# Row sums as a column of the matmul, and one matmul chain two tiles ahead of the other

## The chip, the cores and the metric

The kernel runs on one core of a Trainium2 chip. The metric is the device time of that core in microseconds. Before the change the median of three runs is 1004.01 us (1003.26 to 1006.96). The profiled execution took 1004.53 us, its profile spans 1002.7 us.

Names: PE is the matmul engine TensorE and PEld its load of stationary operands; DVE is VectorE, ACT ScalarE, POOL GpSimd, SP the engine that only issues DMAs here. SBUF and PSUM are the on-chip memories (PSUM has eight banks of 128x512 fp32).

## The reference

4096 nodes with 256 features, and an adjacency matrix `adj` of zeros and ones (4096x4096, fp32).

```
deg = max(row sum of adj, 1)
layer 0: y = relu(((adj + I) @ x / deg + x) @ W0 + b0);  x1 = layernorm(x + y)
layer 1: h = x1 @ Wsa;  s_left, s_right = h @ a_left, h @ a_right
         e = where(adj, exp(-leaky_relu(s_left[:,None] + s_right[None,:], 0.01)), 0)
         x_a = (e / (row sum of e + 1e-5)) @ h
         x_b = adj @ (x1 @ Wg) + bg
         gates a, b = sigmoid([adj @ x1, x1] @ Wa.T + ba), the same with Wb, bb
         out = layernorm(x1 + sigmoid(a * x_a + b * x_b))
```

Layernorm has no scale or shift, so the 256 features of a row of x1 add up to zero.

## The kernel before

Values that need more precision than one fp32r matmul gives are split into a high and a low part (hi, lo), and the products hi·hi, lo·hi, hi·lo are added in PSUM.

**Layer 0** goes over 32 row tiles of 128 nodes. ACT turns fp32 adjacency into bytes (`to_bytes`, L555), PE transposes the packed words in two halves (`turn`, L1092, four transposes each), ACT copies them to SBUF (`copy_words`, L561), DVE makes floats of them in four units (`to_float`, L769), and PE multiplies them with X, 8 matmuls of 128x512 a unit (`sum_unit`, L1103). `tile` in PE's program (L1130) puts these in order: turn half 0 of tile m, units 0 and 1 of tile m-1 (between them two transposes of tile m-2, L1111), turn half 1 of tile m, units 2 and 3, then the product with W0 of tile m-2 (L1119, L1122). x1 goes to DRAM as a hi and a lo part of 256 columns each.

**Layer 1** goes over eight blocks of 512 target nodes, and in a block over 32 steps k, one for each tile of 128 source nodes. In step k

- ACT makes `af` from the adjacency bytes (L651), the exponential `e1x` in PSUM bank 6 (L655, it waits until DVE has read the one before), and `ehi` from the `em` of step k-1 (L664);
- DVE makes `em` from `e1x` and `af` (L893) and `elo` of step k-1 (L902);
- POOL adds `em` to a running sum `acc` (L512 to L519), for the row sums of e;
- PE does the four A matmuls into banks 2 and 3 (L1193, L1194: x1 hi and lo times `af`), then the six E matmuls into banks 0 and 1 (L1204, L1205 with `ehi`, L1208 with `elo`). The x1 tiles are the stationary operand; SP brings them in groups of four tiles into two slots (`xs_in`).

`af`, `em`, `ehi` and `elo` have four slots each, so ACT makes the `af` of step k when PE is past the A matmuls of step k-4. Steps count on through the blocks, so ACT and DVE work up to four steps ahead of PE, across the block boundary too.

**The block boundary.** Ahead of step 31 PE has `row_sums` (L1217): it waits until POOL has added the last `em`, then turns `acc` into row sums with four matmuls of one column (the profile records eight). After step 31 the sums in banks 0 to 3 are taken out as hi and lo parts: `high_parts` on ACT (L697 for A, L703 for E), `low_parts` on DVE (L911), both ahead of their own step 3 of the next block (`AHEAD - 1`). PE's first A and first E matmul of the next block into each bank wait for this (`s_ol`). At steps 2, 8, 14 and 20 of the next block PE multiplies 128 of the 512 nodes by Wsa and Wg (`weights`, L1232, 12 matmuls of 256 or 258 columns), and DVE, ACT and POOL finish them (L922 to L985) some steps later. The last block is finished after the loop.

The first block of layer 1 runs while the last tiles of layer 0 are finished: DVE, ACT and POOL have their work between the steps.

## Time and profile before

| | |
|---|---|
| median of 3 runs | 1004.01 us |
| profiled execution | 1004.53 us, span 1002.7 us |
| PE busy | 950.5 us (95%) |
| DVE busy | 864.0 us (86%) |
| ACT busy | 691.0 us (69%) |
| POOL busy | 499.8 us (50%) |

Busy time is an average over stages with different limits. Matmuls overlap in the pipeline, so a stretch in which PE is busy throughout may still hold waits shorter than a matmul; the distance from one matmul's start to the next one's start tells more. A wait of some engine matters only if PE, or whatever sets the end, then waits for it.

### The profile page before, as it was taken

The numbers are of one execution on the slowest core, as the hardware profiler recorded it, in microseconds if no ns is written. First come the engines' busy times: TensorE is split into PE (matmuls) and PEld (weight loads), VectorE is DVE, ScalarE is ACT, GpSimd is POOL, SyncE is SP. The second block draws the span as 40 slices with busy tenths as digits, with TensorE's granted clock in tenths as the row PEclk, the third lists the DMA queues.
The fourth block names the chain that finished last, engine by engine and source line by source line (L and its number), as shares of the span: only waits on it lengthen the run. The fifth ranks groups of instructions, "written<-read, shape, count | busy, mean of one in ns | idle before, by whom it ended". The sixth has DMA issues, their size and how long they took to land. (4 is left out here: it accounts for less than half of the span.)

```text
span 1002.7 us, 18364 instructions
## 1 busy us (share of the span) xinstructions
PE 950.5 (95%) x4490; PEld 782.4 (78%) x4490; DVE 864.0 (86%) x1702; ACT 691.0 (69%) x1266; POOL 499.8 (50%) x547
## 2 busy tenths in 40 slices
PE   4889999999999989999999999999999999999993
PEld 3668888888888768888788788788878878878873
DVE  5488888888888978799799889979979989997986
ACT  6767666666663658776767777777777777777751
POOL 1233233223322657565656656656656665656661
PEclk9999999999999999999999999999999999999997
DMA  9999989888873344543344333333323334232421
GB/s 334 320 346 301 362 259 282 267 278 268 271 220 121 105 147 185 200 137 119 141 166 148 110 117 123 112 137 109 138 99 132 114 111 140 102 141 107 146 67 49
DMA packets 54042, 176.37 MB, mean 176 GB/s; under 512 B 6354, under 2 KB 20466, under 8 KB 45170
## 3 DMA queue, kind: packets, MB, share of 16 engines
q1 hardware_dynamic: 54002, 175.94, 52.2%
q8 instruction: 12, 0.20, 0.1%
q14 instruction: 28, 0.23, 0.1%
HBM read 159.12 MB, written 16.79 MB: 175 GB/s over the span
## 5 line engine op out<-in xcount | busy, mean ns | idle before, releaser
L519 POOL TENSOR_TENSOR acc<-acc,em 128x512 f32<-128x512 f32 x184 | 271.6, 1476 | 182.6 <-DVE w L956 82.4
L1103 PE MATMUL bank<-X,af 128*128 128x512 f32 x1024 | 261.0, 404 | 5.6 <-DVE X L744 4.8
L902 DVE TENSOR_TENSOR elo<-em,ehi 128x512 fp32r<-128x512 f32 x256 | 260.7, 1019 | 0.0
L893 DVE SCALAR_TENSOR_TENSOR em<-bank,qsr,af 128x512 f32<-128x512 f32 x256 | 190.6, 744 | 56.5 <-ACT bank L655 53.6
L1103 PEld LDWEIGHTS bank<-X,af 128*128 128x128 f32 x1024 | 187.9, 191 | 43.4 <-issue 5.6
L655 ACT ACTIVATE bank<-slB,nsr 128x512 f32 (+1 forms) x256 | 175.1, 684 | 53.8 <-DVE em L893 51.6
L651 ACT ACTIVATE af<-adjw 128x512 fp32r (+1 forms) x256 | 161.0, 629 | 65.6 <-PE bank L1194 61.5
L1193 PE MATMUL bank<-af,xs 128*128 128x512 f32 x512 | 202.2, 395 | 2.6 <-DVE otA_lo L911 2.6
L1204 PE MATMUL bank<-ehi,xs 128*128 128x512 f32 x512 | 201.7, 394 | 3.0 <-ACT ehi L664 2.6
L1205 PE MATMUL bank<-ehi,xs 128*128 128x512 f32 x512 | 200.7, 392 | 0.0
L1194 PE MATMUL bank<-af,xs 128*128 128x512 f32 x512 | 200.2, 391 | 0.0
L1208 PE MATMUL bank<-elo,xs 128*128 128x512 f32 x512 | 160.1, 394 | 1.9 <-DVE elo L902 1.8
L664 ACT CAST ehi<-em 128x512 fp32r<-128x512 f32 x256 | 155.1, 606 | 0.5 <-DVE em L893 0.5
L555 ACT ACTIVATE rowb<-raw 128x1024 uint8<-128x1024 f32 x128 | 135.1, 1057 | 14.8 <-DMA raw<-in_adj_dram 14.2
L484 POOL TENSOR_TENSOR vare<-mv,consts 128x1 f32<-128x1 f32 x64 | 24.8, 387 | 198.1 <-DVE mv L811 177.5
L1204 PEld LDWEIGHTS bank<-ehi,xs 128*128 128x128 f32 x512 | 96.5, 188 | 27.9 <-DVE otE_lo L911 3.5
L769 DVE TENSOR_SCALAR af<-adjw 128x1024 fp32r (+1 forms) x128 | 88.1, 693 | 34.2 <-PE bank L1103 16.0
L1193 PEld LDWEIGHTS bank<-af,xs 128*128 128x128 f32 x512 | 96.5, 188 | 24.8 <-DVE otA_lo L911 5.8
L1208 PEld LDWEIGHTS bank<-elo,xs 128*128 128x128 f32 x512 | 95.7, 189 | 25.5 <-DVE elo L902 6.0
L1205 PEld LDWEIGHTS bank<-ehi,xs 128*128 128x128 f32 x512 | 96.6, 189 | 19.9
L1194 PEld LDWEIGHTS bank<-af,xs 128*128 128x128 f32 x512 | 96.6, 189 | 18.6
L514 POOL TENSOR_TENSOR acc_first<-acc_first,em 128x512 f32<-128x512 f32 x48 | 78.1, 1628 | 44.6 <-DVE em L893 42.0
(97 smaller groups left out, 1044.4 us busy)
## 6 DMA issues: line engine op xcount, KB each, us to landing
raw<-in_adj_dram SPq DMA_DIRECT2D x128, 512.0 KB, 5.1
xs<-x_parts SPq DMA_DIRECT2D x64, 1024.0 KB, 4.8
x_parts<-x1p SPq DMA_DIRECT2D x32, 256.0 KB, 5.7
xe<-x_parts SPq DMA_DIRECT2D x32, 256.0 KB, 3.6
X_in<-in_x_dram SPq DMA_DIRECT2D x8, 512.0 KB, 8.7
xres<-in_x_dram SPq DMA_DIRECT2D x32, 128.0 KB, 4.0
adj_spill<-adjw SPq DMA_DIRECT2D x2, 2048.0 KB, 8.5
adjw<-adj_spill SPq DMA_DIRECT2D x2, 2048.0 KB, 9.7
```

The lines of the kernel that those rows point to most:

```text
L519: pool.tensor_tensor(acc[:, :], acc[:, :], em[:, k % EM_SLOTS, :], ALU.add).then_inc(s_rs, 1)
L651: act.activation(af[:, k % AF_SLOTS, :], chunk, ACT.Copy, bias=-ZERO).then_inc(s_af, 1)
L655: act.activation(e1x[:, :], sl, ACT.Exp, bias=nsr[:, T * PACK + b:T * PACK + b + 1], scale=SLOPE - 1.0).then_inc(s_e1, 1)
L664: act.copy(ehi[:, (k - 1) % EH_SLOTS, :], em[:, (k - 1) % EM_SLOTS, :]).then_inc(s_ehi, 1)
L893: dve.scalar_tensor_tensor(out=em[:, k % EM_SLOTS, :], in0=e1x[:, :], scalar=qsr[:, col:col + 1], in1=af[:, k % AF_SLOTS, :].bitcast(F32), ...
L902: dve.tensor_tensor(elo[:, (k - 1) % EH_SLOTS, :], em[:, (k - 1) % EM_SLOTS, :], ehi[:, (k - 1) % EH_SLOTS, :].bitcast(F32), ALU.subtract) ...
L1103: ins = pe.matmul(bank[i][:, :], af0[:, unit, j * P:(j + 1) * P], X[:, unit * JU + j, :], start=(unit == 0 and j == 0), stop=(unit == UNIT ...
L1193: pe.matmul(accA[c][:, :], hi[c], a, start=start, stop=False, skip_group_check=True)
L1194: ins = pe.matmul(accA[c][:, :], lo[c], a, start=False, stop=stop, skip_group_check=True)
L1204: pe.matmul(accE[c][:, :], hi[c], eh, start=start, stop=False, skip_group_check=True)
L1205: pe.matmul(accE[c][:, :], lo[c], eh, start=False, stop=False, skip_group_check=True)
L1208: ins = pe.matmul(accE[c][:, :], hi[c], el, start=False, stop=stop, skip_group_check=True)
```

## The change

**A column of ones.** The hi part of x1 in DRAM gets a 257th column of ones, the lo part a 257th column of zeros (`DR = D + 1`). PE's second stationary chunk takes columns 129 to 256 instead of 128 to 255 (`source`): feature 128 is left out, and the ones take its place, so that the last row of the second E bank is the row sum of e. As the features add up to zero, feature 128 is minus the sum of the others; that is put into the weights: POOL subtracts row 128 of Wsa and of Wg from all their rows, and Wsa gets a column that hands the row sum on (`s_wd`). The E product with the weights now has 258 columns, and DVE adds the epsilon to its column 256 for each tile (`logits`). POOL's sums, `row_sums` on PE and `sums` on DVE are gone. The weights come by 17 DMAs instead of 5.

**Two steps ahead.** PE's A matmuls of step k+2 stand ahead of the E matmuls of step k, and at a block's start three A steps stand ahead of the first E step. ACT makes `af` two steps further ahead (`floats`). The A banks are taken out ahead of step 1 on ACT and DVE, the E banks ahead of step 3 as before. The x1 tiles come two at a time, into four slots.

**Banks.** `e1x` alternates between banks 6 and 7 in all blocks but the first. The products of the weights are in banks 4 and 5; in the last block each of the four has banks of its own.

**Order in layer 0.** Both halves of a tile are turned ahead of the four units.

```diff
@@ constants and layout
-XS_SLOTS = 2
+XS_SLOTS = 4
+HALF = 2
+LEAD = 2
-FIRST_SUMS = 8
+AHEAD_A = 1
+DROPPED = P
...
+    DR = D + 1
-        x1p = keep("x1p", [P, 2, 2 * D], F32R)
+        x1p = keep("x1p", [P, 2, 2 * DR], F32R)
-        xs, _, at = sb("xs", [P, XS_SLOTS, PACK, 2 * D], F32R, at=a_raw)
+        xs, _, at = sb("xs", [P, XS_SLOTS, HALF, 2 * DR], F32R, at=a_raw)
-        acc, _, at = sb("acc", [P, CHUNK], F32, at=at)
-        acc_first, _, at = sb("acc_first", [P, CHUNK], F32, at=at)
...
-        e1x = bank[6]
-        qE, qA = [bank[4][:, 0:D], bank[4][:, D:2 * D]], [bank[5], bank[7]]
-        qE_last = [bank[4][:, 0:D], bank[6][:, 0:D]]
-        den_ps = bank[7]
-        DEN = D + 4
+        e1x = bank[6:8]
+        qE, qA = [bank[4]] * TPB, [bank[5]] * TPB
+        qE_last, qA_last = [bank[4], bank[6], bank[2], bank[0]], [bank[5], bank[7], bank[3], bank[1]]
 
...
+            def xs_half(n, h):
+
+                after(sp, s_step, HALF * (n - XS_SLOTS + 1))
+                past(sp)
+                T, i = group_of(h * HALF // PACK), h % XS_SLOTS
+                b = h * HALF % PACK
+                sp.dma_start(flat(xs[:, i, :, :]).bitcast(F32), x1_dram[T * PACK * P:(T + 1) * PACK * P, :]
+                             .rearrange("(p b) d -> p (b d)", b=PACK)[:, b * 2 * DR:(b + HALF) * 2 * DR])\
+                    .then_inc(s_xs[i], 16)
+
             def xs_in(n, s):
-
-                after(sp, s_step, PACK * (n - XS_SLOTS + 1))
-                past(sp)
-                T, i = group_of(s), s % XS_SLOTS
-                sp.dma_start(flat(xs[:, i, :, :]).bitcast(F32), x1_dram[T * PACK * P:(T + 1) * PACK * P, :]
-                             .rearrange("(p b) d -> p (b d)", b=PACK)).then_inc(s_xs[i], 16)
...
-            sp.dma_start(Wsa_sb[:, :, :], Wsa.rearrange("(c p) n -> p c n", p=P)).then_inc(s_w3, 16)
-            sp.dma_start(Wg_sb[:, :, 0:D], Wg.rearrange("(c p) n -> p c n", p=P)).then_inc(s_w3, 16)
+            kept = ((0, P, 0, 0), (0, P - 1, 1, DROPPED + 1), (P - 1, P, 1, DROPPED))
+            for p0, p1, c, d in kept:
+                sp.dma_start(Wsa_sb[p0:p1, c, 0:D], Wsa[d:d + p1 - p0, :]).then_inc(s_w3, 16)
+                sp.dma_start(Wg_sb[p0:p1, c, 0:D], Wg[d:d + p1 - p0, :]).then_inc(s_w3, 16)
+                for a, v in enumerate((Wa, Wb)):
+                    sp.dma_start(Wg_sb[p0:p1, c, D + a:D + a + 1],
+                                 v[0:1, d:d + p1 - p0].rearrange("o (p b) -> (o p) b", b=1),
+                                 allow_slow_non_contiguous=True).then_inc(s_w3, 16)
+            for a, W in enumerate((Wsa, Wg)):
+                sp.dma_start(Wrow[:, a, 0:D], on_all(W[DROPPED:DROPPED + 1, :])).then_inc(s_w3, 16)
             for a, v in enumerate((Wa, Wb)):
-                sp.dma_start(Wg_sb[:, :, D + a:D + a + 1], v[0:1, 0:D].rearrange("o (c p) -> p c o", p=P),
-                             allow_slow_non_contiguous=True).then_inc(s_w3, 16)
+                sp.dma_start(Wrow[:, 1, D + a:D + a + 1], on_all(v[:, DROPPED:DROPPED + 1])).then_inc(s_w3, 16)
...
+            pool.memset(x1p[:, :, D:DR].bitcast(F32), 1.0).then_inc(s_const, 1)
+            pool.memset(x1p[:, :, 2 * DR - 1:2 * DR].bitcast(F32), 0.0).then_inc(s_const, 1)
...
-            def sum_step(n, k):
...
+            for m in (NT + 1, NT + 2):
+                tile(m, m - NT)
+            pool.wait_ge(s_w3, 16 * 17)
+            for whole, row, n in ((Wsa_sb, 0, D), (Wg_sb, 1, DG)):
+                for c in range(KC):
+                    pool.tensor_tensor(whole[:, c, 0:n], whole[:, c, 0:n], Wrow[:, row, 0:n], ALU.subtract)\
+                        .then_inc(s_wd, 1)
+            pool.memset(Wsa_sb[:, 0, D:DG], 0.0).then_inc(s_wd, 1)
+            pool.memset(Wsa_sb[:, 1, DR:DG], 0.0).then_inc(s_wd, 1)
+            pool.tensor_copy(Wsa_sb[:, 1, D:DR], ident[:, P - 1:P]).then_inc(s_wd, 1)
...
-            def step(n, sl, slot, k):
+            def floats(n, slot, k):
 
                 T, b = group_of(k // PACK), k % PACK
                 after(act, s_afu, n - AF_SLOTS + 1)
                 chunk = adjw[:, bass.ds(slot, 1), T:T + 1, :].bitcast(U8)\
                     .rearrange("p a g (i b) -> p (a g i) b", b=PACK)[:, :, b]
                 act.activation(af[:, k % AF_SLOTS, :], chunk, ACT.Copy, bias=-ZERO).then_inc(s_af, 1)
-                after(act, s_em, n)
+
+            def step(n, sl, slot, k, first=False):
+
+                T, b = group_of(k // PACK), k % PACK
+                if k == 0:
+                    for lead in range(LEAD):
+                        floats(n + lead, slot, lead)
+                if k + LEAD < NT:
+                    floats(n + LEAD, slot, k + LEAD)
+                after(act, s_em, n if first else n - 1)
                 if not isinstance(n, int):
                     past(act)
-                act.activation(e1x[:, :], sl, ACT.Exp, bias=nsr[:, T * PACK + b:T * PACK + b + 1],
-                               scale=SLOPE - 1.0).then_inc(s_e1, 1)
+                act.activation(e1x[0 if first else k % 2][:, :], sl, ACT.Exp,
+                               bias=nsr[:, T * PACK + b:T * PACK + b + 1], scale=SLOPE - 1.0).then_inc(s_e1, 1)
...
                 n0 = p * NT + NT
                 for k in range(NT):
+                    if k == AHEAD_A:
+                        high_A(p)
                     if k == AHEAD - 1:
-                        high_parts(p)
+                        high_E(p)
...
             act.wait_ge(s_slB[1], 16)
-            act.wait_ge(s_w3, 16 * 5)
+            act.wait_ge(s_wd, 7)
+            act.wait_ge(s_em, NT)
...
-            def sums(count):
-                dve.wait_ge(s_denp, count + 1)
-                after(dve, s_w1, count * TPB)
-                dve.tensor_tensor(den_sb[:, :], den_ps[:, DEN:DEN + TPB],
-                                  epsrow[:, bass.ds(count * TPB, TPB)], ALU.add).then_inc(s_den, 1)
-
-            def logits(nt, i):
+            def low_A(count):
+                low_parts(count, 0, accA, otA_hi, otA_lo)
+
+            def low_E(count):
+                low_parts(count, KC, accE, otE_hi, otE_lo)
+
+            def logits(nt, t, qE=qE, qA=qA):
+                i = t % 2
                 dve.wait_ge(s_q, nt + 1)
-                dve.tensor_tensor(lg[:, i, :], qA[i][:, D:DG],
+                dve.tensor_tensor(lg[:, i, :], qA[t][:, D:DG],
                                   gatex[:, bass.ds(nt, 1), :].rearrange("p a b -> p (a b)"), ALU.add)\
                     .then_inc(s_lg, 1)
...
+                    if k == AHEAD_A:
+                        low_A(p)
                     if k == AHEAD - 1:
-                        low_parts(p)
+                        low_E(p)
                     step(n0 + k, k)
-                    if k == AHEAD + 1:
-                        sums(p)
...
-                for h in range(2):
-                    if there(m):
+                if there(m):
+                    for h in range(2):
                         turn(m, i, h)
-                    for unit in (2 * h, 2 * h + 1):
-                        if there(m - 1):
-                            sum_unit(m - 1, (i - 1) % 2, unit)
-                        if unit == 0 and there(m - 2):
-                            turn_pooled(m - 2, i)
+                for unit in range(UNITS):
+                    if there(m - 1):
+                        sum_unit(m - 1, (i - 1) % 2, unit)
+                    if unit == 0 and there(m - 2):
+                        turn_pooled(m - 2, i)
                 if there(m - 2):
...
+            def source(k):
+
+                tile = xs[:, k // HALF % XS_SLOTS, k % HALF, :]
+                return ([tile[:, c * (P + 1):c * (P + 1) + P] for c in range(KC)],
...
-            def row_sums(count):
-                pe.wait_ge(s_rs, (count + 1) * NT)
-                after(pe, s_qr, count * TPB)
-                for t in range(TPB):
-                    ins = pe.matmul(den_ps[:, DEN + t:DEN + t + 1], acc[:, t * P:(t + 1) * P], consts[:, 3:4],
-                                    start=True, stop=True, skip_group_check=True)
-                ins.then_inc(s_denp, 1)
-
-            def weights(p, nt, t, q=qE):
-                i = t % 2
+            def step(n, k, landed, p):
+
+                if k == 0:
+                    for lead in range(LEAD):
+                        step_A(n + lead, lead, landed(lead), p)
+                if k + LEAD < NT:
+                    step_A(n + LEAD, k + LEAD, landed(k + LEAD), p)
+                step_E(n, k, p)```

PE in the loop of layer 0, one tile, before:

```order
L1092 MATMUL bank<-ident,rowb 128x128 x4
L1097 REGISTER_ALU
L250 REGISTER_ALU
L1103 MATMUL bank<-X,af_74 128x512 x8
L1108 REGISTER_ALU
L1111 MATMUL bank<-ident,pl 128x128 x2
L1103 MATMUL bank<-X,af_74 128x512 x8
L1088 REGISTER_ALU
L1092 MATMUL bank<-ident,rowb 128x128 x4
L1097 REGISTER_ALU
L1103 MATMUL bank<-X,af_74 128x512 x16
```

and after:

```order
L1099 MATMUL bank<-ident,rowb 128x128 x4
L1095 REGISTER_ALU
L1099 MATMUL bank<-ident,rowb 128x128 x4
L1104 REGISTER_ALU
L251 REGISTER_ALU
L1110 MATMUL bank<-X,af_74 128x512 x8
L1115 REGISTER_ALU
L1118 MATMUL bank<-ident,pl 128x128 x2
L1110 MATMUL bank<-X,af_74 128x512 x8
L1104 REGISTER_ALU
L1110 MATMUL bank<-X,af_74 128x512 x16
```

The second four transposes have moved ahead of the 32 matmuls.

PE at a block's end, from the last E matmuls of step 30 on, before:

```order
L1208 MATMUL bank<-elo,xs 128x512 x2
L1217 MATMUL bank<-consts,acc 128x1 x4
L1193 MATMUL bank<-af,xs 128x512
L1194 MATMUL bank<-af,xs 128x512
L1193 MATMUL bank<-af,xs 128x512
L1194 MATMUL bank<-af,xs 128x512
L1204 MATMUL bank<-ehi,xs 128x512
L1205 MATMUL bank<-ehi,xs 128x512
L1204 MATMUL bank<-ehi,xs 128x512
L1205 MATMUL bank<-ehi,xs 128x512
L1208 MATMUL bank<-elo,xs 128x512 x2
```

and after, from the last E matmuls of step 29 on:

```order
L1223 MATMUL bank<-elo,xs 128x512 x2
L1219 MATMUL bank<-ehi,xs 128x512
L1220 MATMUL bank<-ehi,xs 128x512
L1219 MATMUL bank<-ehi,xs 128x512
L1220 MATMUL bank<-ehi,xs 128x512
L1223 MATMUL bank<-elo,xs 128x512 x2
L1219 MATMUL bank<-ehi,xs 128x512
L1220 MATMUL bank<-ehi,xs 128x512
L1219 MATMUL bank<-ehi,xs 128x512
L1220 MATMUL bank<-ehi,xs 128x512
L1223 MATMUL bank<-elo,xs 128x512 x2
```

The matmuls on `acc` are gone, and the last two E steps follow each other with no A step between them.

ACT at the start of a block, with the semaphores that each waits for; before, from step 2 on (`s_afu` counts A steps that PE has done, `s_sum` and `s_step` its last A and E matmuls of a block):

```order
L651 ACTIVATE af<-adjw 128x512
L250 REGISTER_ALU
L655 ACTIVATE bank<-slB,nsr 128x512 [waits s_em]
L664 CAST ehi<-em 128x512 [waits s_step,s_em]
L250 REGISTER_ALU
L694 ISA [waits s_q]
L697 CAST otA_hi<-bank 128x512 [waits s_sum]
L696 REGISTER_ALU
L697 CAST otA_hi<-bank 128x512 [waits s_afu]
L700 REGISTER_ALU
L703 CAST otE_hi<-bank 128x512 [waits s_sum]
L703 CAST otE_hi<-bank 128x512 [waits s_step]
```

and after, from the end of step 1 on:

```order
L664 CAST ehi<-em 128x512 [waits s_step,s_em]
L642 ISA [waits s_afu]
L642 ACTIVATE af<-adjw 128x512
L655 ACTIVATE bank<-slB,nsr 128x512 [waits s_em]
L662 REGISTER_ALU
L664 CAST ehi<-em 128x512 [waits s_step,s_em]
L703 REGISTER_ALU
L706 CAST otE_hi<-bank 128x512 [waits s_sum]
L706 CAST otE_hi<-bank 128x512 [waits s_step]
```

The copies of the A banks are no longer here (they stand ahead of step 1), and the `af` ahead of the E copies is now that of step 4, which waits for PE's first A step of the new block.

## Rows read from the trace of the kernel before

**Rows 1.** The page: busy us, share of the span, instructions of each engine.

```profile
PE 950.5 (95%) x4490; PEld 782.4 (78%) x4490; DVE 864.0 (86%) x1702; ACT 691.0 (69%) x1266; POOL 499.8 (50%) x547
```

**Rows 2.** Timeline of PE, block 4: start us, length us, instruction.

```profile
657.06 0.28 PE L1232 MATMUL bank<-Wsa_sb_hi,otE_hi 128*128 128x256 f32 x1
...
660.82 0.39 PE L1193 MATMUL bank<-af,xs 128*128 128x512 f32 x1
...
663.09 0.39 PE L1193 MATMUL bank<-af,xs 128*128 128x512 f32 x1
```

**Rows 3.** Timeline of PE at the ends of blocks 3 and 4; in brackets idle time and releaser.

```profile
645.60 1.05 PE L1217 MATMUL bank<-consts,acc 128*128 128x1 f32 x8 [1.12 <-POOL acc L519]
646.50 0.48 PE L1193 MATMUL bank<-af,xs 128*128 128x512 f32 x1
...
728.86 0.48 PE L1193 MATMUL bank<-af,xs 128*128 128x512 f32 x1
```

**Rows 4.** Groups by line, 403 to 975 us: busy, mean ns, idle before.

```profile
L519 POOL TENSOR_TENSOR acc<-acc,em 128x512 f32<-128x512 f32 x161 | 234.9, 1459 | 166.1 <-DVE w L956 82.4 <-DVE mv L979 66.3 <-DVE res L985 10.4
L902 DVE TENSOR_TENSOR elo<-em,ehi 128x512 fp32r<-128x512 f32 x222 | 233.6, 1052 | 0.0
...
L1208 PEld LDWEIGHTS bank<-elo,xs 128*128 128x128 f32 x446 | 83.8, 189 | 19.1 <-DVE elo L902 1.8
```

**Rows 5.** Timeline of ACT, then DVE, start of block 4.

```profile
648.88 1.08 ACT L703 CAST otE_hi<-bank 128x512 fp32r<-128x512 f32 x2
...
655.98 0.63 ACT L651 ACTIVATE af<-adjw 128x512 fp32r x1 [0.51 <-PE bank L1194]
656.52 0.68 ACT L655 ACTIVATE bank<-slB,nsr 128x512 f32 x1
657.13 0.60 ACT L664 CAST ehi<-em 128x512 fp32r<-128x512 f32 x1
...
650.14 1.28 DVE L911 TENSOR_TENSOR otE_lo<-bank,otE_hi 128x512 fp32r<-128x512 f32 x2
...
657.23 0.75 DVE L893 SCALAR_TENSOR_TENSOR em<-bank,qsr,af 128x512 f32<-128x512 f32 x1 [0.85 <-ACT bank L655]
657.89 0.68 DVE L902 TENSOR_TENSOR elo<-em,ehi 128x512 fp32r<-128x512 f32 x1
```

**Rows 6.** Timeline of PE, block 4, the A matmul that released ACT.

```profile
655.48 0.39 PE L1194 MATMUL bank<-af,xs 128*128 128x512 f32 x1
```

**Rows 7.** Timeline of PE, the first block, and of DVE there.

```profile
343.73 0.50 PE L1208 MATMUL bank<-elo,xs 128*128 128x512 f32 x1 [1.16 <-DVE elo L902]
...
361.19 0.74 PE L1208 MATMUL bank<-elo,xs 128*128 128x512 f32 x2 [0.60 <-DVE elo L902]
...
375.24 0.50 PE L1204 MATMUL bank<-ehi,xs 128*128 128x512 f32 x1 [1.51 <-ACT ehi L664]
...
400.25 0.49 PE L1193 MATMUL bank<-af,xs 128*128 128x512 f32 x1
...
405.62 0.39 PE L1193 MATMUL bank<-af,xs 128*128 128x512 f32 x1
...
339.62 1.38 DVE L828 TENSOR_SCALAR u<-u,mv,rstd 128x256 f32<-128x256 f32 x1
```

**Rows 8.** Timeline of PE, one tile of layer 0, and ACT's copy there.

```profile
196.46 2.09 PE L1103 MATMUL bank<-X,af 128*128 128x512 f32 x8
198.39 0.60 PE L1092 MATMUL bank<-ident,rowb 128*128 128x128 f32 x4
...
203.16 0.38 PE L1092 MATMUL bank<-ident,rowb 128*128 128x128 f32 x2
...
199.11 0.59 ACT L561 COPY adjw<-bank 128x512 f32 x1 [0.48 <-PE bank L1092]
```

**Rows 9.** Timeline of PE, the last block's row sums.

```profile
976.14 1.05 PE L1217 MATMUL bank<-consts,acc 128*128 128x1 f32 x8 [1.34 <-POOL acc L519]
```

**Rows 10.** DMA issues by line: KB each, us to landing.

```profile
xs<-x_parts SPq DMA_DIRECT2D x64, 1024.0 KB, 4.8
```

More of the change, by code:

```diff
@@ L541, in _ @@
+            with pool.Fori(0, NB - 1) as p:
+                for t in range(TPB):
+                    norm_scale(t % 2, s_mv, p * TPB + t + 1, s_rstd1, p * TPB + t)
             for t in range(TPB):
@@ L891, in step @@
                 after(dve, s_elo, n - EM_SLOTS + 1)
-                after(dve, s_rs, n - EM_SLOTS + 1)
-                dve.scalar_tensor_tensor(out=em[:, k % EM_SLOTS, :], in0=e1x[:, :],
+                dve.scalar_tensor_tensor(out=em[:, k % EM_SLOTS, :], in0=e1x[0 if first else k % 2][:, :],
                                          scalar=qsr[:, col:col + 1], in1=af[:, k % AF_SLOTS, :].bitcast(F32),
@@ L1188, in step, with step_A @@
+            def step_A(n, k, landed, p):
+                hi, lo = source(k)
+                if k % HALF == 0:
+                    pe.wait_ge(s_xs[k // HALF % XS_SLOTS], landed)
                 pe.wait_ge(s_af, n + 1)
-                a, eh, el = af[:, k % AF_SLOTS, :], ehi[:, k % EH_SLOTS, :], elo[:, k % EH_SLOTS, :]
+                a = af[:, k % AF_SLOTS, :]
                 for c in range(KC):
-                    if start and p is not None:
+                    if k == 0 and p is not None:
@@ L1196, in step, with step_E @@
+                    if k == NT - 1 and c == 0:
                         ins.then_inc(s_sum, 1)
                 ins.then_inc(s_afu, 1)
+            def step_E(n, k, p):
+                hi, lo = source(k)
+                eh, el = ehi[:, k % EH_SLOTS, :], elo[:, k % EH_SLOTS, :]
                 pe.wait_ge(s_ehi, n + 1)
                 for c in range(KC):
-                    if start and p is not None:
+                    if k == 0 and p is not None:
                         pe.wait_ge(s_ol, 2 * KC * p + 3 + KC + c)
-                    if start and p is None and c == 1:
+                    if k == 0 and p is None and c == 1:
@@ L1240, in _ @@
             for k in range(NT):
[L1241 to L1243 removed]
+                step(k, k, lambda j: 16 * (j // ROUND) + 16, None)
                 if k == 0:
```

164 lines of the change are left out of this document (62 added, 102 removed).

## The prediction, made before the changed kernel ran

> **What bounds the kernel now.** The page comes first: PE is busy 95% of the span, DVE 86%, ACT 69%, POOL 50% [rows 1]. So the question is where PE waits, and the timeline of PE answers it.
>
> Steady steps. In a block, steps start 2.27 us apart (660.82 to 663.09), ten matmuls of 0.227 us, and a step with the weights takes 3.76 (657.06 to 660.82), so `weights` costs 1.49 [rows 2]. A block without any wait would take 32 x 2.267 + 4 x 1.49 = 78.5 us. From the last step of block 3 to that of block 4 it is 728.86 - 646.50 = 82.36 [rows 3]. So each boundary costs 3.85 us, and inside a block there is nothing to win.
>
> Where the 3.85 goes: PE sat idle 1.12 us for POOL's last sum, and the row sums took 0.90 (645.60 to 646.50) [rows 3]; with the slow start behind them some 2.2. The other 1.65 are the waits for the eviction.
>
> The other engines don't bound a step. ACT's `af`, `e1x` and `ehi` start 0.54 and 0.61 us apart and the third lasts 0.60, 1.75 in all; DVE's `em` and `elo` take 0.66 and 0.68 when undisturbed [rows 5]. POOL's sum takes 1.46, and while it runs `elo` takes up to 1.4, 1.05 in the mean [rows 4]. DVE is freed of this by the change, but PE does not wait for it inside a block.
>
> **The change part by part**, against the profiled execution (1004.53 us).
>
> *Row sums, blocks 1 to 7.* With POOL's sums and `row_sums` gone, nothing stands between E of step 30 and the last step. This is inside the boundary's 3.85 for six boundaries (1 to 2, up to 6 to 7). The last block has it once more, 1.34 + 0.90 = -2.2 us [rows 9, 3]. The 258 columns instead of 256 are nothing beside 0.12 us a matmul.
>
> *The eviction.* Let E of step 31 end at 0. The A banks are complete three E steps earlier (3 x 6 x 0.227 = 4.1 us before), and their ACT and DVE copies need 1.1 and 1.3 us [rows 5], so the first A step of the new block doesn't wait. PE does A of steps 0, 1, 2 until 2.72. The E banks are late, because of what stands ahead of them on ACT: the `af` of step 4 needs a free slot, which is A of step 0, that is, PE in the new block. Its fourth matmul starts at 0.68, and ACT follows 0.50 after such a start (655.48 to 655.98) [rows 5, 6]: 1.18. Then `e1x` 1.72, `ehi` 2.33, `otE_hi` 2.9 and 3.4, each about 0.55 long. DVE: `em` of step 2 at 2.45, `elo` of step 1 at 3.1, `otE_lo` at 3.75 to 4.4 and to 5.0 (1.28 for the two). E of step 0 starts its first bank at 4.5 and its second at 5.1, and ends at about 6.1, where without a wait it would end at 2.72 + 1.36 = 4.08. So the boundary costs 2.0 us instead of 3.85: six times, -11.1. Bounds: nothing, if the copies got in earlier (7 x 2.0 more gained), and 3.85, the old price, if something else were late there.
>
> The boundary from the first block to the second cost little before: 405.62 - 400.25 less two steps of 2.267 is 0.83 [rows 7]. It becomes 2.0: +1.2.
>
> ACT and DVE enter the boundary with their lead. Slots bound it as before: the `af` of step n+2 waits for A of step n-2, which PE does just ahead of E of step n-4. Before, `af` of step n waited for A of step n-4, just ahead of the same E.
>
> *The first block.* PE waited 1.16 and 0.60 for `elo` while DVE finished layer 0, and 1.51 for `ehi` [rows 7]. Ahead of the first, DVE's scaling of `u` (256 elements) took 1.38 us [rows 7], beside a sum of POOL; `elo`, with twice the elements, takes 0.68 undisturbed [rows 5], so at least 0.7 goes there, and 0.37 in the mean at each `elo` in between. I count the first two as gone (-1.8), a third of the last (-0.5; the rest is a meeting of ACT and DVE that stays), and the row sums (-0.9): -3.2. Bounds: -0.9 (only the row sums) and -5.
>
> *Order in layer 0.* Eight matmuls start at 196.46 and would end at 198.27; the transposes start at 198.39, so entering them from the long matmuls costs 0.12 [rows 8]. Entered from the end of the product they cost nothing extra. One entry less in each of the 28 looped tiles: -3.4. PE now needs ACT's last bytes and second copy at a tile's start instead of at its middle. In the trace this copy starts at 199.11, and only because the second turn came at 198.39; the next tile starts at 203.16 [rows 8]. So 3.4 us are to spare. Bounds: 0 and -5.
>
> *What I cost at nothing.* The half slots: a slot is free after E of step 2n-7 and wanted for A of step 2n, after E of step 2n-3, which is four steps, 9.1 us, against 4.8 to land a transfer of twice the size [rows 10]; without that cover PE would wait at each pair of tiles. Twelve more DMAs for the weights stand ahead of the x1 tiles of step 24 on SP's queue, once, in the same 9 us of slack. POOL's seven operations on the weights lie in the first block, long ahead of their use. Tail: E is evicted after the last matmul, then the weights, then the same chain: 0.
>
> Sum: -2.2 - 11.1 + 1.2 - 3.2 - 3.4 = -18.7 us, so 985.8 for an execution like the profiled one. That one lies 0.5 above the median, so I forecast **985.3 us**.
>
> A rule of the Trainium skill bears on the relief of DVE. Rows first: `elo` takes 0.68 with POOL idle and 1.05 in the mean [rows 5, 4]. The page "SBUF — State Buffer" (the section on engine and AXI ports) says that DVE and GpSimd share a port pair under an exclusive lock, held for the whole instruction, so that the other blocks. By that rule, the trace agrees: DVE loses 0.37 x 32 = 12 us a block.
>
> A second one speaks against the change. The page "DMA: Bandwidth & Descriptors" (how a descriptor splits into AXI transactions) says that a descriptor that does not start at a multiple of 256 B fetches bytes it does not use. Rows of x1 are now 2056 bytes. No run here shows it; by that rule an x1 transfer would need one more transaction in 17, which the slack covers.
>
> **The rivals.**
>
> *The boundary stays as it was* (8%): some other link in the chain at the boundary is late, such as the loop's own start, and it costs 3.85. For it: my chain of 6 us has nine links, each read from elsewhere. Against: the row sums alone were 2.2 of the 3.85. Then the 7 x 1.85 = 13.0 come back: 985.3 + 13.0 = 998.
>
> *The eviction is hidden* (7%): 7 x 2.0 more is gained, 971. Against: the order of ACT's program, in which the slot wait stands ahead of the copy.
>
> *DVE was the bound* (2%): the 12 us a block of the lock come back in seven blocks: 985.3 - 7 x 12 = 901 at most. By the skill's rule DVE is freed; but between boundaries PE's steps are all 2.27 apart [rows 2], so there is nothing to give it to.
>
> *Stationary loads from odd words* (4%), the slower end. The x1 chunks now start at 0, 129, 257 and 386 words; five of ten loads a step start at an odd word, 1280 in all. A load takes 189 ns and hides behind a matmul of 227 [rows 4, 2]. If such a load took longer than 227 + 14.6 = 242 ns, the 18.7 us would be eaten up (18.7 / 1280 = 14.6 ns); at twice the length (378) it would be 985.3 + 1280 x 0.151 = 1179. For it: no load in the trace starts so. Against: it is 128 words in a row either way.
>
> *Layer 0 waits for ACT* (4%), slower too: if turning both halves first left PE waiting w in each tile, 28 x w - 3.4 is added; from w = 0.79 us on the change is not faster. Against: the 3.4 us to spare. At 1.5 us: 985.3 + 3.4 + 42 = 1031.
>
> **How the numbers follow.** The forecast's case has 75%: 980 to 991, from the bounds of the first block and of layer 0 and half a microsecond either way at each boundary. The range is to hold 8 in 10: up to 997, just short of the stayed boundary, and down to 976, half of the hidden eviction. A measurement can tell about 0.5%, 5 us: below 999.0 is faster, above 1009.0 slower. Faster: 75 + 7 + 2, and half of the 8 and more, since 998 lies under 999: 88%. Same: 6%. Slower: 6%, the two slower rivals less their mild cases.
>
> **What would show it.** In the profile after: no POOL line over `acc`; `elo` at 0.68 in the mean; the distance between the same steps of neighbouring blocks 80.5 us; the first A matmul of a block right behind the last E one; an idle time of some 1.5 us ahead of the first E matmul, released by `otE_lo`; layer 0's tiles 9.0 us apart; step distance 2.27 unchanged. I would be wrong if steps were longer than 2.27 (loads, x1 tiles late), or if the idle time at a boundary came out at zero or above 3.

## The result, and the profile after

The kernel after took **1022.44 us** (median of 4 runs, 1020.71 to 1026.96), the kernel before 1004.71 beside it (4 runs, 1003.26 to 1006.96). The ratio is 1.019 [1.0148, 1.0232]: slower by 1.5 to 2.3%, where 985.3 us was forecast. The profiled execution took 1026.96 us, the longest of the four.

The page of the kernel after: busy time of each engine, and from section 2 the granted clock in 40 slices.

```profile
span 1025.1 us, 17470 instructions
...
PE 953.5 (93%) x4426; PEld 780.2 (76%) x4426; DVE 746.8 (73%) x1726; ACT 681.7 (66%) x1266; POOL 116.7 (11%) x308
...
PEclk9999999999999989999999999999999999999997
...
q14 instruction: 52, 0.43, 0.1%
```

Against [rows 1] POOL fell from 499.8 to 116.7 us and DVE from 864.0 to 746.8. PE has no more work than before (64 recorded matmuls fewer, the row sums) and 22 us more of span, so PE waits, or works slower. Marks from PE's timeline say where (us, both profiled executions):

| stretch | before | after | difference |
|---|---|---|---|
| start to the first A matmul of layer 1 | 321.30 | 316.91 | -4.4 |
| to the first weights matmul (block 0 is done) | 88.88 | 101.43 | +12.6 |
| six blocks, weights to weights | 494.88 | 510.89 | +16.0 |
| to the first weights matmul of the last block | 76.28 | 73.15 | -3.1 |
| to the last output DMA | 19.39 | 20.77 | +1.4 |

The new order itself moves work between two rows. Since the A matmuls run two steps ahead, eight of them more (148 instead of 140), 1.8 us, stand ahead of the first weights matmul, and eight fewer in the last block. So the second row holds +1.8 and the fourth -1.8 that cost nothing together.

The distances of the six blocks are 82.03, 84.20, 87.07, 86.59, 86.98 and 84.02, where before all lay between 82.22 and 83.08. Only the first of them has no new wait. What PE waited for in this stretch, from the view of waits of the kernel after (us in total, times, longest; L1223 is the E matmul with `elo`, L1219 the one with `ehi`):

```profile
PE bank L1223 <- DVE elo L907: 13.0, 5, 3.5
PE bank L1219 <- DVE otE_lo L914: 7.7, 6, 1.6
```

The second line is the wait that was forecast. The first is new: PE waits for `elo` at the last step of five blocks. Here is one of them, in the timeline of PE (start, duration, instruction, idle time before it and its releaser):

```profile
655.10 0.39 PE L1220 MATMUL bank<-ehi,xs 128*128 128x512 f32 x1
658.95 1.22 PE L1223 MATMUL bank<-elo,xs 128*128 128x512 f32 x2 [3.46 <-DVE elo L907]
659.96 0.68 PE L1203 MATMUL bank<-af,xs 128*128 128x512 f32 x1
660.44 0.63 PE L1204 MATMUL bank<-af,xs 128*128 128x512 f32 x1
660.86 0.63 PE L1203 MATMUL bank<-af,xs 128*128 128x512 f32 x1
```

After the wait the matmuls start 0.43 us apart, about twice the usual distance. The view by windows has the granted clock (in the column after POOL's) for such a stretch, behind the wait and in steady steps:

```profile
659.00:662.00 3.00, 3.00 (x7) 2.21 (x8) 2.35 (x4) 0.00 (x0) 0.00 (x0) 0.50 0.15 42
680.00:685.00 5.00, 5.00 (x23) 4.03 (x23) 4.46 (x10) 3.85 (x8) 0.00 (x0) 1.00 0.30 105
```

0.50 is the lower of PE's two levels, 1.2 GHz. So a wait of 3.5 us costs more than itself. The three longest of the five waits (3.4 to 3.5 us) have such a stretch, the two of 1.3 us have none. The kernel before had it too, at two of its boundaries, those with 82.57 and 83.08 us between the marks (granted clock 0.50 from 812.4 to 815.6 and from 894.3 to 897.5). And here is DVE in the same place, then ACT:

```profile
649.71 0.40 DVE L991 TENSOR_SCALAR res<-r,mv,rstd 128x256 f32<-128x256 f32 x1
654.32 0.75 DVE L898 SCALAR_TENSOR_TENSOR em<-bank,qsr,af 128x512 f32<-128x512 f32 x1 [4.21 <-ACT bank L655]
658.20 0.69 DVE L907 TENSOR_TENSOR elo<-em,ehi 128x512 fp32r<-128x512 f32 x1 [3.13 <-issue]
...
650.11 0.67 ACT L655 ACTIVATE bank<-slB,nsr 128x512 f32 x1
650.72 0.60 ACT L664 CAST ehi<-em 128x512 fp32r<-128x512 f32 x1
...
655.11 0.62 ACT L664 CAST ehi<-em 128x512 fp32r<-128x512 f32 x1 [1.57 <-DVE em L898]
```

DVE stands still twice, for 4.21 and 3.13 us. The profile puts the first down to ACT, but ACT's exponential was ready at 650.78, 3.5 us before `em` started. At the second it names nothing: `ehi` was ready at 655.73 and `elo` started at 658.20. This is where DVE's loop over the blocks turns: its branch back is recorded at 648.9. The queue that carries instructions had this much to do from 480 to 950 us (packets, MB, share), first before, then after:

```profile
q14 instruction: 7, 0.06, 0.0%
```

```profile
q14 instruction: 31, 0.25, 0.2%
```

That is 24 packets more, of some 8 KB each, about five for each of the five times that the loop jumps back.

In the first block there is another kind of wait. SP's queue, then PE:

```profile
359.31 0.29 SPq L416 DMA_DIRECT2D Wsa_sb<-in_L_gnn_W_sa_dram  x1
359.64 2.03 SPq L417 DMA_DIRECT2D Wg_sb<-in_L_gnn_W_gcnb_dram  x1
361.72 5.39 SPq L419 DMA_DIRECT2D Wg_sb<-in_L_gnn_Wa_dram  x1
367.15 5.50 SPq L419 DMA_DIRECT2D Wg_sb<-in_L_gnn_Wb_dram  x1
...
376.77 0.83 SPq L372 DMA_DIRECT2D xs<-x_parts  x2
...
383.70 0.79 PE L1203 MATMUL bank<-af,xs 128*128 128x512 f32 x1 [10.71 <-DMA xs<-x_parts]
384.29 0.63 PE L1204 MATMUL bank<-af,xs 128*128 128x512 f32 x1
384.72 0.63 PE L1203 MATMUL bank<-af,xs 128*128 128x512 f32 x1
```

The four transfers of 127 rows keep SP from 359.3 to 372.7. The two for the single columns take 5.4 and 5.5 us to issue, where the columns of 128 rows ahead of them take 0.42. The x1 tiles are issued only behind all this, and PE waits 10.71 us, again at half clock for some 5 us behind the wait. The view of DMA from 361 to 377 us has the rate in slices of 0.4 us; below it is the queue's line from 366.7 to 372.3 alone (packets, MB, share of 16 engines' time):

```profile
GB/s 14 20 36 31 49 23 26 23 23 26 23 26 23 26 44 23 23 23 23 23 23 23 23 23 23 23 23 23 8 1 0 21 1 5 0 0 95 87 59 95
```

```profile
q1 hardware_dynamic: 127, 0.13, 6.8%
```

127 packets of 1024 bytes are the rows of `Wg`'s transfer, issued at 359.64. They take 5.6 us, 23 GB/s; those of `Wsa` just ahead of them take some 5.2. SP is free of the two column issues 0.3 to 0.4 us after these row transfers end (at 366.68 and 372.32). So it isn't the columns that are slow, whose 4-byte packets all pass within 2 us behind the rows: they stand in a queue that is still busy with the 127 rows.

The Trainium skill's page "DMA: Bandwidth & Descriptors" (section on why a DMA increments its semaphore by 16) states which engines share a copy: the largest number up to 16 that divides the slowest dimension of both its sides, so that 128 partitions use 16 and 127 use one. By that rule, the trace agrees: 6.8% of the time of 16 engines is about the time of one.

The third thing is small and everywhere: the steps. First A matmuls of four steps of block 4, after:

```profile
677.74 0.39 PE L1203 MATMUL bank<-af,xs 128*128 128x512 f32 x1
...
680.06 0.39 PE L1203 MATMUL bank<-af,xs 128*128 128x512 f32 x1
...
682.37 0.39 PE L1203 MATMUL bank<-af,xs 128*128 128x512 f32 x1
...
684.70 0.40 PE L1203 MATMUL bank<-af,xs 128*128 128x512 f32 x1
```

They stand 2.32 us apart, where it was 2.27 [rows 2]: 0.05 in each of 256 steps, an estimate of 12.8 us. The loads themselves don't show it (line, engine, operation and count, then busy us and mean ns of one, then idle time before them):

```profile
L1204 PEld LDWEIGHTS bank<-af,xs 128*128 128x128 f32 x352 | 67.7, 192 | 14.6
...
L1219 PEld LDWEIGHTS bank<-ehi,xs 128*128 128x128 f32 x352 | 66.1, 188 | 27.3 <-DVE otE_lo L914 12.0
```

188 to 192 ns, as the 189 of [rows 4].

### The profile page after: what moved, and what is told of

It is laid out like the page before. It is cut to its first block, busy times and chain, and to the rows that moved or that the text cites. A ratio compares the mean times of both kernels' runs of the same rounds, so it can differ in the third digit from the quotient of the medians.

```text
span 1025.1 us, 17470 instructions
## 1 busy us (share of the span) xinstructions
PE 953.5 (93%) x4426; PEld 780.2 (76%) x4426; DVE 746.8 (73%) x1726; ACT 681.7 (66%) x1266; POOL 116.7 (11%) x308
## 4 chain that ended last, share of the span: by engine, by line
PE 78%; issue 6%; DVE 6%; SPq 3%; DMA 3%; ACT 2%; DVEq 0%; POOL 0%; ACTq 0%; POOLq 0%
PE bank L1110 21%; PE bank L1223 10%; PE bank L1203 10%; PE bank L1219 10%; PE bank L1204 9%; PE bank L1220 9%; PE bank L1246 4%; PE bank L1099 2%; DMA raw<-in_adj_dram 2%; DVE elo L907 2%; PE bank L1126 1%; SPq L419 1%; ACT bank L655 1%; SPq L307 1%; PE bank L1118 1%
## 5 line engine op out<-in xcount | busy, mean ns | idle before, releaser
L898 DVE SCALAR_TENSOR_TENSOR em<-bank,qsr,af 128x512 f32<-128x512 f32 x256 | 191.9, 749 | 180.8 <-ACT bank L655 179.8
L642 ACT ACTIVATE af<-adjw 128x512 fp32r (+1 forms) x256 | 160.0, 630 | 161.5 <-PE bank L1204 158.6
L1110 PE MATMUL bank<-X,af 128*128 128x512 f32 x1024 | 251.5, 399 | 5.5 <-DVE X L750 4.8
L1110 PEld LDWEIGHTS bank<-X,af 128*128 128x128 f32 x1024 | 189.3, 190 | 43.9 <-issue 5.5
L1203 PE MATMUL bank<-af,xs 128*128 128x512 f32 x512 | 205.9, 402 | 11.4 <-DMA xs<-x_parts 10.7
L1219 PE MATMUL bank<-ehi,xs 128*128 128x512 f32 x512 | 204.3, 399 | 10.6 <-DVE otE_lo L914 9.2
L1204 PE MATMUL bank<-af,xs 128*128 128x512 f32 x512 | 204.3, 399 | 0.0
L1220 PE MATMUL bank<-ehi,xs 128*128 128x512 f32 x512 | 202.2, 395 | 0.0
L907 DVE TENSOR_TENSOR elo<-em,ehi 128x512 fp32r<-128x512 f32 x256 | 174.3, 681 | 15.7 <-issue 9.8
L655 ACT ACTIVATE bank<-slB,nsr 128x512 f32 (+1 forms) x256 | 173.2, 677 | 3.2 <-DVE em L898 3.0
L1223 PE MATMUL bank<-elo,xs 128*128 128x512 f32 x512 | 161.6, 397 | 13.0 <-DVE elo L907 13.0
L664 ACT CAST ehi<-em 128x512 fp32r<-128x512 f32 x256 | 155.1, 606 | 17.0 <-DVE em L898 17.0
L1219 PEld LDWEIGHTS bank<-ehi,xs 128*128 128x128 f32 x512 | 96.4, 188 | 38.9 <-DVE otE_lo L914 12.3
L1203 PEld LDWEIGHTS bank<-af,xs 128*128 128x128 f32 x512 | 98.2, 192 | 35.7 <-DMA xs<-x_parts 11.2
L1223 PEld LDWEIGHTS bank<-elo,xs 128*128 128x128 f32 x512 | 96.4, 189 | 37.5 <-DVE elo L907 15.1
L1204 PEld LDWEIGHTS bank<-af,xs 128*128 128x128 f32 x512 | 98.3, 192 | 21.3
L1220 PEld LDWEIGHTS bank<-ehi,xs 128*128 128x128 f32 x512 | 96.5, 189 | 22.0
L500 POOL TENSOR_TENSOR vare<-mv,consts 128x1 f32<-128x1 f32 x64 | 12.3, 192 | 816.4 <-DVE mv L985 610.6
L552 ACT COPY adjw<-bank 128x512 f32<-128x512 f32 (+1 forms) x64 | 37.0, 580 | 55.2 <-PE bank L1099 55.2
L823 DVE SCALAR_TENSOR_TENSOR bank<-u,VB 128x256 f32<-128x256 f32 x128 | 53.0, 434 | 0.0
```

What stands on the lines that cost most here:

```text
L642: act.activation(af[:, k % AF_SLOTS, :], chunk, ACT.Copy, bias=-ZERO).then_inc(s_af, 1)
L655: act.activation(e1x[0 if first else k % 2][:, :], sl, ACT.Exp, bias=nsr[:, T * PACK + b:T * PACK + b + 1], scale=SLOPE - 1.0).then_inc(s_ ...
L664: act.copy(ehi[:, (k - 1) % EH_SLOTS, :], em[:, (k - 1) % EM_SLOTS, :]).then_inc(s_ehi, 1)
L898: dve.scalar_tensor_tensor(out=em[:, k % EM_SLOTS, :], in0=e1x[0 if first else k % 2][:, :], scalar=qsr[:, col:col + 1], in1=af[:, k % AF_ ...
L907: dve.tensor_tensor(elo[:, (k - 1) % EH_SLOTS, :], em[:, (k - 1) % EM_SLOTS, :], ehi[:, (k - 1) % EH_SLOTS, :].bitcast(F32), ALU.subtract) ...
L1110: ins = pe.matmul(bank[i][:, :], af0[:, unit, j * P:(j + 1) * P], X[:, unit * JU + j, :], start=(unit == 0 and j == 0), stop=(unit == UNIT ...
```

## The experiments

Three suspects, then: the transfers of 127 rows, DVE's loop turn, and the odd start of the x1 chunks. The first four runs take them one by one. The kernel before took 1007.57 us on that chip (median of 22), so ratios tell more than times, from one group of runs to the next. Added lines shift the line numbers in some runs: in e2, e7, e8, e11 and e12 L1207 is the first A matmul and L1223 the E matmul with `ehi`, in e4 and e10 L1195 is the A matmul and L1219 the row sums.

**The transfers of 127 rows alone (e1).** 127 = 112 + 15, so the rows go in two pieces (what waits for the weights now counts 21 DMAs):

```diff
-            kept = ((0, P, 0, 0), (0, P - 1, 1, DROPPED + 1), (P - 1, P, 1, DROPPED))
+            kept = ((0, P, 0, 0), (0, 112, 1, DROPPED + 1), (112, P - 1, 1, DROPPED + 113), (P - 1, P, 1, DROPPED))
```

> The changed kernel, with the weight DMAs of 127 partitions cut into 112 and 15 partitions (21 DMAs instead of 17). Theory Q (the 127-partition DMAs run on one DMA engine, hold up SP's queue by 13 us and so the x1 tiles): the wait of 10.7 us before step 24 of the first block goes, and with it the half clock behind it (some 3 us); the time falls by 11 to 14 us against the changed kernel, to 1008 to 1012. Rival (the number of DMAs on SP's queue is what costs): four more DMAs, so the wait stays or grows, and the time stays at 1022 or above.

Measured: 1015.18 us, ratio 1.0071 [1.0051, 1.0091]. Against 1.019 that is 1.2%, 12 us, as expected; the time itself lies above the 1012 that were said, as this chip is slower by 3 us. The wait for the x1 tiles has shrunk from 10.7 to 1.0 us, though there are four more DMAs:

```profile
364.54 0.43 SPq L419 DMA_DIRECT2D Wg_sb<-in_L_gnn_Wa_dram  x1
365.00 0.43 SPq L419 DMA_DIRECT2D Wg_sb<-in_L_gnn_Wb_dram  x1
...
366.58 0.40 SPq L417 DMA_DIRECT2D Wg_sb<-in_L_gnn_W_gcnb_dram  x1
```

First A matmul to first weights matmul is 89.2 us instead of 101.4. The waits for `elo` stay (8.7 us, five times) and so do the 31 packets of q14. So it was not the number of the DMAs but their shape that made the long wait; it is worth 1.2% of the time.

**DVE's code moved (e2).** 38 semaphore increments ahead of DVE's first block and 38 behind it, ahead of the loop:

```diff
+            for _ in range(38):
+                past(dve)
             dve.wait_ge(s_tab, len(EARLY) + 4)
...
             block_steps(0)
+            for _ in range(38):
+                past(dve)
             with dve.Fori(1, NB - 1) as p:
```

> The changed kernel with 76 instructions that only count up a semaphore on DVE, 38 behind the first and 38 behind the second block of the second layer, so that the code of DVE's loop over blocks lies 76 instructions later. Theory C (code position: the loop's code has just outgrown what DVE keeps, and is fetched again at each turn): the waits of 1.3 to 3.5 us for elo at the ends of blocks 2 to 6 go, block to block comes to 82 us instead of 84 to 87, and the time falls by some 15 to 19 us to 1004 to 1008. Rival (DVE is late at the block's start because of the new order of evictions and waits): nothing changes, 1022, or 3 us more for the added instructions.

Measured: 1011.95 us, ratio 1.004 [1.0025, 1.0055], 1.5% less than the kernel after though DVE has 76 instructions more to do. All six blocks now take 82.05 us, PE has no wait for `elo`, and q14 is back at 7 packets from 480 to 950 us. PE's waits there:

```profile
PE bank L1223 <- DVE otE_lo L914: 9.6, 6, 1.6
```

The wait for the x1 tiles is still there:

```profile
386.77 0.79 PE L1207 MATMUL bank<-af,xs 128*128 128x512 f32 x1 [12.25 <-DMA xs<-x_parts]
```

The code of the loop is the same; only its position differs. So the stalls at the loop's turn came from where the code lies, and are worth 1.5%. That the loop has outgrown something, as I supposed, is not so: DVE's records of one turn, those on registers and semaphores among them, are 284 in the kernel after and in e2, and 312 in the kernel before. The Trainium skill's page "Runtime: NRT & Kernel Launch" (instruction fetch mechanics) says that a taken branch whose target is outside a window of two pages forces a fetch of the target before execution can go on. By that rule, the trace agrees: packets and stalls come and go together. It gives pages of 16 KiB; the packets here are of some 8 KB.

**The same from the other side (e3).** The kernel before with eight increments ahead of its loop:

```diff
             block_steps(0)
+            for _ in range(8):
+                past(dve)
             with dve.Fori(1, NB - 1) as p:
```

> The kernel before with 8 instructions that only count up a semaphore on DVE ahead of its loop over blocks. Theory C in the form that the end of the loop's code crosses a boundary (in the changed kernel the loop ends 8 instructions later): DVE now stalls for 2 to 4 us at each turn of the loop, as in the changed kernel, and as it has three to four steps of lead, PE waits 0 to 3 us more at each of five boundaries: 1004 to 1020, with DVE idle at the start of each block. Rival (code position is harmless): same as before, 1004 to 1005, and no idle time of DVE there.

Measured: 1006.40 us, ratio 0.9987 [0.9975, 0.9998], no stall, q14 at 7 packets. My reckoning was wrong: I took the loop of the kernel after to end 8 instructions later than before, and by DVE's records it ends 85 earlier. Its first branch back is the 2077th record in the kernel after, the 2153rd in e2, the 2162nd in the kernel before and the 2170th in e3 (a turn of layer 0's loop has 210 records in each, so the counts compare). Only the first of these places stalls. So e3 moved the loop further away, and tested nothing of the kernel after. That the position decides rests on e2; between which places the stalls begin is open.

**Odd words in the kernel before (e4).** Its x1 slots one word further in SBUF (and one other tile, `slB0`, 256 bytes further to make room, in e4 to e6, e9 and e10 alike):

```diff
-        xs, _, at = sb("xs", [P, XS_SLOTS, PACK, 2 * D], F32R, at=a_raw)
+        xs_all, _, at = sb("xs", [P, ODD + XS_SLOTS * PACK * 2 * D], F32R, at=a_raw)
+        xs = xs_all[:, ODD:].rearrange("p (a b n) -> p a b n", a=XS_SLOTS, b=PACK)
```

> The kernel before with the x1 tiles in SBUF one word (4 bytes) further, so that all ten stationary loads of a step start at an odd word; nothing else changes. Theory O (the steps of 2.32 us instead of 2.27 in the changed kernel come from the odd starts of its x1 chunks): steps of 2.32 us or more, and 256 x 0.05 = 12 us more or about that: 1015 to 1018. Rival (something else, such as DVE's faster reads or the x1 DMAs, slows PE): steps of 2.27, 1004 to 1005.

Measured: 1008.13 us, ratio 0.9998 [0.9984, 1.0013]: no difference in the time, where 1015 to 1018 was expected. Yet the steps did become longer, 2.324 us, exactly as in the kernel after. What hides it is the boundary: PE's wait for POOL's last sum [rows 3] is gone. Here the waits of e4 and, below, of e10, in which the same slots start 256 bytes further and the steps are short:

```profile
PE bank L1195 <- DVE otA_lo L913: 3.7, 6, 0.7
```

```profile
PE bank L1219 <- POOL acc L521: 6.6, 6, 1.1
PE bank L1195 <- DVE otA_lo L913: 2.6, 4, 0.7
```

In the kernel before POOL, with its waits for DVE between the sums, kept a pace nearly PE's own: a slower PE only used up its wait for POOL. The stretches of half clock at the boundaries are gone in e4 too. The six blocks take 495.42 us in e4, 494.88 before, where 192 steps 0.047 longer would add 9.0; 6.6 of that were PE's waits for POOL. With the row sums gone from POOL, nothing hides longer steps.

**Which offsets (e5, e6, e9, e10).** `ODD = 2`, `8`, `16` and `64` words in the same kernel, one profiled execution each, for the steps alone.

> The kernel before with the x1 tiles 2 words (8 bytes) further in SBUF, for the distance of steps alone. If only odd words cost, steps come every 2.27 us, as before. If a load must start at a multiple of more than 8 bytes, they come every 2.32, as with one word.

> The kernel before with the x1 tiles 8 words (32 bytes) further. Theory: a start at a multiple of 32 bytes is as good as the old one, 2.27 us a step. Rival: only starts at multiples of 64 bytes or more are, 2.32.

> The kernel before with the x1 tiles 16 words (64 bytes) further, for the distance of steps. 1, 2 and 8 words gave 2.32, 2.31 and 2.33 us. Theory: a load that starts at a multiple of 64 bytes is as fast as before, 2.27. Rival: only multiples of more, 2.32 again.

> The same with 64 words (256 bytes). If the load wants its 512 bytes at a multiple of 256 or less, 2.27; if it wants 512, or if it is not the start of the load that costs (but where the tiles lie against the other tiles, say), 2.32.

| offset of the x1 slots | 0 | 4 B | 8 B | 32 B | 64 B | 256 B |
|---|---|---|---|---|---|---|
| mean step, us | 2.277 | 2.324 | 2.307 | 2.332 | 2.333 | 2.278 |

(0 is the kernel before itself; the mean takes in the few waits inside blocks, so 2.277 here is the 2.27 of [rows 2].) So it isn't odd words: a start at 64 bytes is as bad, though I had expected 8, 32 or 64 bytes to be free. Of the offsets tried only the multiple of 256 is. As `slB0` had moved there too, it isn't that tile.

**Both repairs (e7).** The edits of e1 and e2 together, in the kernel after.

> The changed kernel with the weight DMAs of 127 partitions cut into 112 and 15 and with DVE's loop code 76 instructions later, together. If the two causes are separate, their gains add: 12 and 15 us off, 995 to 997, and what is left against the 985 that was forecast is the longer step (256 x 0.05 = 12 us). If they share a part (the half clock behind a wait, say), 998 to 1003.

Measured: 998.02 us (997.25 to 1000.38; the kernel before 1007.11 there), ratio 0.9905 [0.9884, 0.9926]. 1.2% and 1.5% add up to 2.7%, and between 1.019 and 0.9905 lie 2.85%: within the intervals the two are separate. The six blocks take 82.04 to 82.06 us. One wait for x1 tiles is left:

```profile
379.68 0.50 PE L1207 MATMUL bank<-af,xs 128*128 128x512 f32 x1 [1.08 <-DMA xs<-x_parts]
```

**The E eviction one step earlier (e8).** e7 with one constant changed, so that ACT and DVE take the E banks out ahead of their step 2:

```diff
-AHEAD = 4
+AHEAD = 3
```

> The one before it, with the copies of the E banks on ACT and DVE ahead of step 2 instead of step 3 of the next block, so that no af that waits for PE stands ahead of them. Theory (the 1.6 us idle at each block's start is ACT held by the slot wait): the idle time goes, block to block falls from 82.05 to 80.1, seven boundaries give 12 to 14 us, so 982 to 984. Rival (the copies themselves, 2.4 us from the last matmul on, set the wait): at most 0.5 us a boundary, 992 to 995.

Measured: 985.96 us (983.27 to 987.06), ratio 0.9792 [0.9769, 0.9814]. The six waits for `otE_lo` are gone and the blocks take 80.03 us: 2.0 less, seven times with the first, 14 us. The median fell by 12.1; where the other 2 are no run here shows, and executions differ by as much.

**Aligned x1 chunks (e11, e12).** e8 with the ones in column 0, feature 255 dropped instead of 128, and the low part in SBUF `DR` words behind the high part, 320 in e11 and 288 in e12. The chunks then start at multiples of 256 and of 128 bytes:

```diff
-    DR = D + 1
+    DR = 320
...
-                return ([tile[:, c * (P + 1):c * (P + 1) + P] for c in range(KC)],
-                        [tile[:, DR + c * (P + 1):DR + c * (P + 1) + P] for c in range(KC)])
+                return ([tile[:, c * P:c * P + P] for c in range(KC)],
+                        [tile[:, DR + c * P:DR + c * P + P] for c in range(KC)])
```

> The kernel of e8 (both repairs and AHEAD = 3) with the x1 rows laid out otherwise: the ones stand in column 0, the dropped feature is 255, and in SBUF the low part starts 320 words behind the high part, so that every stationary chunk of the x1 tiles starts at a multiple of 256 bytes. Same number of matmuls and loads, same columns; the x1 transfers write 257 of every 320 words, in pieces of 1028 bytes. Theory (the position of the stationary chunks sets the step): the step falls from 2.32 to 2.278 us, as in e10; 8 x 31 steps x 0.043 = 10.7 us less than e8, so about 975 us. Rival (the step of after is longer for another reason of its layout, such as the matmuls of 258 columns' banks or the order of the chain two steps ahead): the step stays at 2.32 and the time at 986. Rival (the smaller pieces of the transfers make PE wait): waits for xs in the first steps of a pair, more than 986.

> As e11, with the low part 288 words behind the high part: the chunks of the x1 tiles start at multiples of 128 bytes, half of them at no multiple of 256. If 128 bytes are enough: step 2.278 and about 975 us. If 256 bytes are wanted: half of the loads from x1 are slow, step 2.30 to 2.33, between 980 and 986 us.

Measured, beside 1006.12 us for the kernel before: e11 **969.99 us** (968.68 to 970.80), ratio 0.964 [0.9623, 0.9657]; e12 984.12 us, ratio 0.9784 [0.9765, 0.9803]. Steps of e11, first A matmuls again:

```profile
642.73 0.39 PE L1207 MATMUL bank<-af,xs 128*128 128x512 f32 x1
...
644.99 0.39 PE L1207 MATMUL bank<-af,xs 128*128 128x512 f32 x1
...
647.26 0.39 PE L1207 MATMUL bank<-af,xs 128*128 128x512 f32 x1
```

2.265 us, 2.271 in the mean over the blocks, against 2.320 in e12 and 2.321 in e8. 128 bytes are not enough. PE has no wait for x1 tiles in e11, so the smaller pieces of their transfers cost nothing.

e12 shows it inside one step too. There the hi chunks start at multiples of 256 bytes and the lo chunks do not. The only places where hi follows hi are from one `elo` matmul to the next and on to the first A matmul, and there the matmuls stand 0.227 us apart in the mean. At the other eight, hi to lo and lo to hi, it is 0.232 to 0.234. So one such chunk lengthens the distance ahead of it and the one behind it, which is why e12, with four of ten loads off, costs nearly as much as the kernel after.

Between e11 and e12 lie 14.1 us; 256 steps at 0.049 are 12.5 of them. That e11 came out 5 us below the 975 that were said is in part a step of 2.271 instead of 2.278. A block of e11 takes 78.43 us, which is the 78.5 that the prediction gave for a block without any wait.

## Why the prediction was wrong

It was wrong in three places, none of which was a term of the sum; each had been set to nothing.

- **"Twelve more DMAs for the weights stand ahead ... in the same 9 us of slack" failed.** I counted the DMAs and did not look at their shapes. Four of them have 127 rows and held SP for 13.4 us (359.31 to 372.70), longer than the slack. With the same rows in pieces of 112 and 15, sixteen more DMAs than before nearly fit into it: the weights keep SP for 9.6 us, and PE waits 1.0 (e1). Price 1.2%.
- **"Step distance 2.27 unchanged" failed.** The start of the stationary operand was a rival with 4%, priced only by a load that outlasts a matmul (242 ns). The loads stayed at 188 to 192 ns and still the matmuls stand 0.232 us apart instead of 0.227. The mechanism "odd words" was also not quite it: any start off a multiple of 256 bytes that I tried does it. Price 12.5 us by the steps of e11 against e12, 14.1 by their times.
- **There was no term for DVE's code.** The rival "the boundary stays" named the loop's own start among the late links, with 8% and at the old price of 3.85 us. What happened is a new price: up to 5 us more a block in five blocks. Price 1.5%.

The terms that were in the sum, by the runs that are free of these three:

- *The eviction, 3.85 to 2.0:* right. In the first undisturbed boundary of the kernel after

```profile
494.12 0.50 PE L1219 MATMUL bank<-ehi,xs 128*128 128x512 f32 x1 [1.60 <-DVE otE_lo L914]
```

  is the forecast idle time of "some 1.5 us", and the block of 82.03 is 80.4 + 1.6 for the longer steps, where 80.5 was said. e7 shows it six times. Before, the six blocks had 82.48 in the mean, so they gained 12.2 instead of 11.1, two stretches of half clock among it.
- *The A banks don't wait:* right, the view of waits of the kernel after has no matmul waiting for `otA_lo`.
- *First and last block (-2.2, +1.2, -3.2, sum -4.2):* in e7 these two and the tail take 181.78 us against 184.55 before, and 3.2 of longer steps and 1.1 of the last wait for x1 are in that. Without them -7.1, so the term was too small by 3. Some 2.3 of it lie in the first block with its boundary: there I counted a third of PE's wait of 1.51 for `ehi` as gone, and in e7 it is gone whole. The rest of the 3 is not shown in its parts.
- *Layer 0, -3.4:* the mechanism was right, the size was off. A tile takes 9.11 us instead of 9.17, so 28 x 0.06 = -1.7, half of the 0.12 a tile that I gave. The 4.4 us by which layer 1 started earlier in the profiled execution is not this alone: seven profiled executions of the new order (after, e1, e2, e7, e8, e11, e12) start layer 1 at 316.9 to 322.5 us, 319.8 in the mean, and seven of the old at 321.3 to 323.3, 322.3 in the mean, 2.5 later.
- *DVE by the lock:* `elo` is at 681 ns in the mean as said, from 1019 on the page before, and as said it brought nothing inside a block: steps are 2.27 in e11 too.
- *Tail 0:* right, 19.40 in e7. The 20.77 of the kernel after isn't the change's: in e3, e5 and e10, with the tail of the kernel before, it is some 20.8 too.

Against the kernel before beside it, the forecast was a saving of 18.7 us. The kernel after lost 17.7 instead. e7 saves 9.1, and with 12.8 for the longer steps that would be 21.9, 3 more than forecast; the terms above (12.2, 7.1 and 1.7 to 2.5) say 21.0 to 21.8. So the change does what its sum says, and a little more. Of the 36.4 us between forecast and result 26.8 are the two faults repaired in e7 and 12.8 the steps, less the 3. That 998.0 less 12.8 is 985.2, next to the 985.3 of the forecast, is luck: on that chip the kernel before was 2.4 us slower. The rival "the eviction is hidden", at 7%, was one constant away: e8 shows its waits gone. e11, with all four edits, is 3.6% faster than the kernel before.

## What to carry to other kernels

Price each new DMA by its shape and not by its count: 127 rows cost the queue 5.6 us where 112 and 15 do not, and all that stands behind them waits. When a change moves data to another offset or code to another place, the place itself is an edit; look for stationary operands off a multiple of 256 bytes and for instruction packets at each turn of a loop. A cost can be there and not show, as in e4: before calling it nothing, ask what wait is hiding it and whether the change takes that wait away.
